# The last chunk's output in two halves, ahead of the chunks before it, in the drain of a memory stage

## The diff under test

The three drain steps are written out by hand, in another order. Chunk 7 (LAST) is worked in two halves of two batch rows, through o1 to o4, statistics, z, transposition, `ffn`, sum and store. Its hidden values take halves of two PSUM banks. Chunk 6 gets `ps_p[:, 0:2]`, which the state chain has left, for its product with w_o and for its `ffn`; chunk 7 keeps the old tiles and has a tile `ms_last` of its own for the mean squares. Chunk 7's o1 to o4 stand ahead of the statistics, z and `ffn` of chunks 5 and 6. The final store of chunk 7 is two transfers. The steps of the loop are the same, but in step 7 the sum and the statistics of chunk 5 move behind chunk 7's o1 and o2 on DVE.

```diff
-    STEPS = range(NM + 3)
+    LAST = NM - 1
+    HB = B // 2
+    STEPS = range(NM)
+    def part(tile, k):
+        return tile if k is None else tile[:, HB * k:HB * (k + 1)]
+    def upto(c, k):
+        return c + 1 + (k or 0)
+    def hidden_ps(k):
+        return split(bank[3][:]) if k is None else bank[3 - k][:, 0:HB * MC].rearrange("p (b n) -> p b n", b=HB)
+    def out_ps(c):
+        return m.ps_p[:, 0:2].rearrange("p k (a n) -> p k a n", a=2) if c == LAST - 1 else ps_o
+    def ffn_ps(c):
+        return m.ps_p[:, 0:2] if c == LAST - 1 else ps_g
+    def ms_of(c):
+        return ms_last if c == LAST else ms
...
+        store(LAST - 2)
+        store(LAST - 1)
+        for k in range(2):
+            sp.wait_ge(x4_ready, 2 * LAST + k + 1)
+            sp.dma_start(part(out_c[LAST], k), part(x_c[LAST], k)).then_inc(x4_out, 16)
...
+        def copy_zT(c, k=None):
+            act.wait_ge(zT_turned, upto(c, k))
+            if c > LAST - 2:
+                act.wait_ge(f_ready, 2 * c)
...
 on_tensor, behind the loop
+        o1(LAST, 0)
+        o1(LAST, 1)
+        o4(LAST - 1)
+        o2(LAST, 0)
+        o2(LAST, 1)
+        o3(LAST, 0)
+        o3(LAST, 1)
+        o4(LAST, 0)
+        o4(LAST, 1)
+        turn(LAST - 2)
+        ffn(LAST - 2)
+        turn(LAST - 1)
+        turn(LAST, 0)
+        ffn(LAST - 1)
+        turn(LAST, 1)
+        ffn(LAST, 0)
+        ffn(LAST, 1)
...
 on_gpsimd, behind the loop
+        scale_h(LAST, 0)
+        scale_h(LAST, 1)
+        bias_gate(LAST)
+        inverse_rms(LAST - 1)
+        deviation(LAST - 2)
+        inverse_rms(LAST)
+        deviation(LAST - 1)
+        deviation(LAST, 0)
+        deviation(LAST, 1)
...
 on_vector, behind the loop
+        o1(LAST, 0)
+        o1(LAST, 1)
+        o2(LAST, 0)
+        o2(LAST, 1)
+        add_output(LAST - 2)
+        statistics(LAST - 2)
+        scale_output(LAST - 1)
+        put_z(LAST - 2)
+        scale_output(LAST, 0)
+        add_output(LAST - 1)
+        lower_zT(LAST - 2)
+        statistics(LAST - 1)
+        scale_output(LAST, 1)
+        add_output(LAST, 0)
+        add_output(LAST, 1)
+        put_z(LAST - 1)
+        statistics(LAST, 0)
+        statistics(LAST, 1)
+        add_ffn(LAST - 2)
+        put_z(LAST, 0)
+        lower_zT(LAST - 1)
+        put_z(LAST, 1)
+        lower_zT(LAST, 0)
+        lower_zT(LAST, 1)
+        add_ffn(LAST - 1)
+        add_ffn(LAST, 0)
+        add_ffn(LAST, 1)
```

More of the change, by code:

```diff
@@ L1338, in remember @@
     zT, zT_lo = sb("zT", [P, CH, B * P]), sb("zT_lo", [P, CH, B * P])
-    norms, factor, ms = sb("norms", [P, 6, B]), sb("factor", [P, B]), sb("ms", [P, 3, B])
+    norms, factor = sb("norms", [P, 6, B]), sb("factor", [P, B])
+    ms, ms_last = sb("ms", [P, 3, B]), sb("ms_last", [P, 3, B])
     stats, mv, rstd, tmp = sb("stats", [P, B, 6]), sb("mv", [P, B, 2]), sb("rstd", [P, B]), sb("tmp", [P, B])
@@ L1370, in valid, with batches, turned_ps @@
         return 0 <= c < NM
-    STEPS = range(NM + 3)
+    LAST = NM - 1
[3 more added lines that the diff above has]
+        return tile if k is None else tile[:, HB * k:HB * (k + 1)]
+    def batches(k):
+        return range(B) if k is None else range(HB * k, HB * (k + 1))
+    def upto(c, k):
[8 more added lines that the diff above has]
+        return ms_last if c == LAST else ms
+    def turned_ps(c, k):
+        return ffn_ps(c) if k is None else ps_g[:, k].rearrange("p (g n) -> p g n", g=CH)
     def terms(name, c):
@@ L1416, in on_sync @@
                 store(c - 3)
-        sp.wait_ge(x4_out, 16 * NM)
+        store(LAST - 2)
[3 more added lines that the diff above has]
+            sp.dma_start(part(out_c[LAST], k), part(x_c[LAST], k)).then_inc(x4_out, 16)
+        sp.wait_ge(x4_out, 16 * (NM + 1))
     def on_tensor(pe):
@@ L1461, in c4, with o1 @@
                 ins.then_inc(st_ready, 1)
-        def o1(c):
+        def o1(c, k=None):
             s = c % 2
@@ L1467, in o1 @@
             pe.wait_ge(g_ready, 2 * c + 2)
[L1468 to L1471, removed]
+            for i, b in enumerate(batches(k)):
+                pe.matmul(hidden_ps(k)[:, i], g1[s][:, b].rearrange("p a n -> p (a n)"), G[s][:, b], start=True, stop=False)
+                ins = pe.matmul(hidden_ps(k)[:, i], ws1[s][:, b], aqb[s][:, b], start=False, stop=True)
@@ L1472, in o1 @@
             ins.then_inc(z2_ready, 1)
[L1474 to L1478, removed]
-            s = c % 2
[L1480 to L1485, removed]
-            ins.then_inc(r_ready, 1)
@@ L1488, in o4, with o2 @@
[L1488 to L1494, removed]
+        def o2(c, k=None):
+            pe.wait_ge(h_ready, upto(c, k))
+            for i, b in enumerate(batches(k)):
+                ins = pe.matmul(hidden_ps(k)[:, i], aF[c % 2][:, b], h[:, b], start=True, stop=True)
+            ins.then_inc(ah_ready, 1)
@@ new lines, in o3, with o4 @@
+        def o3(c, k=None):
+            s = c % 2
+            pe.wait_ge(G2_ready, upto(c, k))
+            pe.wait_ge(hab_ready, upto(c, k))
+            for i, b in enumerate(batches(k)):
+                pe.matmul(hidden_ps(k)[LO, i], g2[s][:, b, 0], G2[:, b], start=True, stop=False)
+                ins = pe.matmul(hidden_ps(k)[LO, i], ws2[s][:, b, 0:HALF], hab[:, b], start=False, stop=True)
+            ins.then_inc(r_ready, 1)
+        def o4(c, k=None):
+            pe.wait_ge(rF_ready, upto(c, k))
+            if c == LAST:
+                pe.wait_ge(gated, LAST - 1)
+            elif c < LAST - 1:
+                pe.wait_ge(gated, c)
+            for b in batches(k):
+                ins = pe.matmul(out_ps(c)[:, b // 2, b % 2], rF[:, b], w_o[:], start=True, stop=True)
+            ins.then_inc(o_ready, 1)
@@ L1495, in turn @@
+        def turn(c, k=None):
+            pe.wait_ge(zn_ready, upto(c, k))
             if c == 0:
@@ L1497, in turn, with ffn @@
                 pe.wait_ge(m.kv_taken, NCH)
-            pe.wait_ge(x4_ready, 2 * c)
+            if c == LAST - 1:
+                pe.wait_ge(gated, c + 1)
+            else:
+                pe.wait_ge(x4_ready, 2 * (c if c < LAST else LAST - 1))
             for g in range(CH):
-                for b in range(B):
-                    ins = pe.transpose(ps_g[:, g, cols(b, P)], z[:, b, g * P:(g + 1) * P], ident[:])
+                for i, b in enumerate(batches(k)):
+                    ins = pe.transpose(turned_ps(c, k)[:, g, cols(i, P)], z[:, b, g * P:(g + 1) * P], ident[:])
             ins.then_inc(zT_turned, 1)
[L1504 to L1508, removed]
+        def ffn(c, k=None):
+            pe.wait_ge(zT_ready, upto(c, k))
+            pe.wait_ge(zTlo_ready, upto(c, k))
+            for b in batches(k):
+                for j, rows_j in enumerate((zT, zT_lo)):
                     for g in range(CH):
-                        ins = pe.matmul(ps_g[:, b // 2, cols(b % 2, C)], r32(part[:, g, cols(b, P)]), r32(w_t[:, g]),
-                                        start=k == 0 and g == 0, stop=k == 1 and g == CH - 1)
+                        ins = pe.matmul(ffn_ps(c)[:, b // 2, cols(b % 2, C)], r32(rows_j[:, g, cols(b, P)]), r32(w_t[:, g]),
+                                        start=j == 0 and g == 0, stop=j == 1 and g == CH - 1)
                 if b % 2:
@@ L1525, in on_tensor @@
                 o1(c - 1)
-            if valid(c):
-                c2(c)
+            c2(c)
             if valid(c - 1):
                 o2(c - 1)
-            if valid(c):
-                c3(c)
+            c3(c)
             if valid(c - 3):
@@ L1535, in on_tensor @@
                 o3(c - 1)
-            if valid(c - 1) and not valid(c):
-                o4(c - 1)
             if valid(c - 3):
@@ L1542, in on_tensor @@
                 c1(c + 1)
-            if valid(c - 1) and valid(c):
-                o4(c - 1)
+                if valid(c - 1):
+                    o4(c - 1)
+        o1(LAST, 0)
[15 more added lines that the diff above has]
+        ffn(LAST, 1)
     def on_scalar(act):
@@ L1563, in c4, with sigmoid2, r_out, mean_squares @@
                 act.activation(state[1 - c % 2][:], split(bank[2 * j][:]), ACT.Copy).then_inc(ws_ready, 1)
[L1565 to L1574, removed]
-            if c:
[L1576 to L1583, removed]
+        def sigmoid2(c, k=None):
+            act.wait_ge(z2_ready, upto(c, k))
+            act.activation(part(sg2, k), hidden_ps(k), ACT.Sigmoid).then_inc(sg2_ready, 1)
+        def r_out(c, k=None):
+            act.wait_ge(r_ready, upto(c, k))
+            act.activation(part(rF[LO], k), hidden_ps(k)[LO], ACT.Copy).then_inc(rF_ready, 1)
+        def mean_squares(c, k=None):
+            act.wait_ge(o_ready, upto(c, k))
+            if c:
+                act.wait_ge(ms_ready, B * c + HB * (k or 0))
+            for b in batches(k):
+                act.activation(junk[:, b], out_ps(c)[:, b // 2, b % 2], ACT.Square, scale=C ** -0.5,
+                               accum_out=ms_of(c)[:, 0, b:b + 1]).then_inc(ms_ready, 1)
```

(108 more changed lines are left out.)

## What the kernel has to compute

```python
for c0 in range(0, S, CHUNK):                  # 8 chunks, one after the other
    g = _grad_fn(W_state, k[:, sl], v[:, sl]) * GRAD_SCALE
    g = g * jnp.minimum(MAX_GRAD_NORM / gn, 1.0)
    (S_state, W_state), Wtraj = jax.lax.scan(step, (S_state, W_state), xs)
    h = jax.nn.silu(jnp.einsum('btd,btod->bto', q[:, sl], W1t))
    outs.append(jnp.einsum('bto,btpo->btp', h, W2t))
out = retrieved @ Wo.T
out = out * jax.lax.rsqrt(jnp.mean(out * out, -1, keepdims=True) + EPS) * norm_g
return out * (hidden @ gW.T + gb)
...
x = x + _L0_attn_b_ref(_layernorm(x, axis=-1), ...)
x = x + _L0_ffn_ref(_layernorm(x, axis=-1), L0_ffn_weight)
```

## Baseline

| what | before |
|---|---|
| median of 3 runs (lowest to highest) | 1186.75 us (1185.11 to 1186.81) |
| the profiled execution | 1184.83 us, span 1182.4 us |
| granted TensorE clock, mean of the span | 0.952 |
| busy: PE, DVE, ACT, POOL | 91%, 85%, 68%, 19% of the span |
| end of the last DVE sum; end of the span | 1179.03 us; 1182.4 us |

### Profiler output for the unedited kernel

The page is one execution under the profiler, slowest core; times in us unless marked ns, Lnnn a source line. Parts: engine busy times, 40 slices in busy tenths (PEclk is TensorE's granted clock), DMA queues, the critical chain, the costliest instruction groups (busy, mean ns, idle before and its releaser), DMA issues. The chain is left out here.

```text
span 1182.4 us, 22162 instructions
## 1 busy us (share of the span) xinstructions
PE 1081.3 (91%) x8566; PEld 598.4 (51%) x8566; DVE 1006.6 (85%) x1591; ACT 804.2 (68%) x1628; POOL 229.2 (19%) x295
## 2 busy tenths in 40 slices
PE   5997799999999999999999999966999986989974
PEld 4884333333333333333333333345777755888864
DVE  7777999999999999999999999514799995488975
ACT  4461488888888888888888888931757673334431
POOL 6415100000000000000000000032333222556551
PEclk9997699999999999999999999988999996999996
DMA  7693313441442244134404400221233136433401
GB/s 270 155 353 132 55 28 58 65 61 25 73 66 46 40 73 65 32 54 65 65 22 72 73 20 12 74 82 58 63 125 136 67 122 179 131 112 100 131 19 53
DMA packets 87317, 101.56 MB, mean 86 GB/s; under 512 B 21868, under 2 KB 57196, under 8 KB 87212
## 3 DMA queue, kind: packets, MB, share of 16 engines
q1 hardware_dynamic: 86380, 98.56, 34.7%
q10 hardware_dynamic: 832, 1.58, 0.4%
HBM read 55.09 MB, written 43.88 MB: 84 GB/s over the span
## 5 line engine op out<-in xcount | busy, mean ns | idle before, releaser
L653 ACT ACTIVATE prob<-ps_s 128x512 f32<-128x512 f32 x1024 | 555.9, 597 | 114.6 <-PE ps_s L723 97.1
L674 DVE TENSOR_REDUCE maxes<-ps_m 128x2 f32<-128x1024 f32 x512 | 606.8, 1219 | 17.2 <-PE ps_m L712 13.7
L735 PE MATMUL ps_o<-prob,v_ones 128*32 128x256 f32 x4096 | 327.4, 391 | 7.8 <-issue 7.2
L723 PE MATMUL ps_s<-q_stack,k_stack 64*128 64x512 f32 x1024 | 261.5, 500 | 0.0
L712 PE MATMUL ps_m<-k_stack,q_stack 62*128 62x512 f32 x1024 | 218.9, 420 | 14.8 <-DVE maxes L674 11.1
L723 PEld LDWEIGHTS ps_s<-q_stack,k_stack 64*128 64x128 f32 x1024 | 99.5, 184 | 210.9 <-ACT prob L653 186.3
L735 PEld LDWEIGHTS ps_o<-prob,v_ones 128*32 128x32 f32 x4096 | 81.6, 108 | 192.1 <-issue 100.7
L712 PEld LDWEIGHTS ps_m<-k_stack,q_stack 62*128 62x128 f32 x1024 | 100.9, 192 | 31.6 <-DVE maxes L674 24.3
L615 POOL COPY v_ones<-v_all 128x512 f32<-128x512 f32 x16 | 9.9, 616 | 530.7 <-PE ps_o L735 530.7
L1103 DVE TENSOR_TENSOR x_all<-x_all,p_a 128x512 f32<-128x512 f32 x16 | 11.0, 685 | 49.9 <-PE p_a L1181 49.9
L69 DVE BATCH_NORM_STATS2 p_stats<-x_all 128x6 f32<-128x256 f32 x128 | 44.9, 413 | 6.1 <-DMA x_all<-in_x_dram 5.2
(11 more groups left out here) (244 smaller groups left out, 1473.5 us busy)
## 6 DMA issues: line engine op xcount, KB each, us to landing
qk_parts<-p_parts SPq DMA_DIRECT2D x32, 512.0 KB, 7.4
q_stack<-qk_parts SPq DMA_DIRECT2D x96, 128.0 KB, 4.7
k_stack<-qk_parts SPq DMA_DIRECT2D x96, 128.0 KB, 7.7
oT<-o_sb SPq DMA_DIRECT2D x32, 256.0 KB, 4.0
x_all<-in_x_dram SPq DMA_DIRECT2D x8, 512.0 KB, 9.9
heads<-oT SPq DMA_DIRECT2D x16, 256.0 KB
inverse<-inverse_sums SPq DMA_DIRECT2D x16, 256.0 KB
out_dram<-x_all SPq DMA_DIRECT2D x8, 512.0 KB, 3.3
```

The costliest lines, as they stand in the source:

```text
L653: act.activation(prob[at % P_RING][:, h], ps_s[:, (GH * at + h) % S_RING], ACT.Exp, scale=HD ** -0.5).then_inc(exp_done, 1)
L674: dve.tensor_reduce(maxes[:, i // 2, i % 2], ps_m[:, i % M_PAIRS], AX.X, ALU.max).then_inc(m_taken, 1)
L723: pe.matmul(ps_s[:, (GH * (UNITS * slot + KT * qc + kt) + h) % S_RING], r32(k_st[slot][rows, pair, kt * P:(kt + 1) * P]), r32(q_st[slot][r ...
L735: ins = pe.matmul(ps_o[32 * h:32 * h + 32, queries], v_st[slot][:, kt, h], prob[(UNITS * slot + KT * qc + kt) % P_RING][:, h, queries], st ...
```

## On the chip

Run time stayed within half a per cent, down by 0.46%.

| what | before | after |
|---|---|---|
| median, runs | 1186.90 us, 9 | 1181.77 us, 9 |
| ratio to before, 95% interval | | 0.9954, 0.9939 to 0.997 |
| the profiled execution's span | 1182.4 us | 1180.2 us |
| drain: start of the last gradient write to end of the last DVE sum | 44.46 us | 38.19 us |
| from the last sum to the end of the span | 3.37 us | 3.67 us |

The account below looks back on a forecast made before the run. The prediction took one chunk's chain through all engines as the bound. The last sum at 1173.5 instead of 1179.0 us gives 5.5, the halved store 0.3: 5.8 off 1186.75, so 1180.9 us, range 1177.5 to 1184.3.

Parts of the forecast that it names:

- DVE's fixed order: In the drain, DVE's order decides when the pieces of chunks 5, 6 and 7 run, with chunk 6's low part near 1164 us.
- chunk 6's feed-forward product: In the drain, this product costs 3.77 us at the lower clock and ends near 1167.5 us.
- the start of chunk 7's gating: In the drain, chunk 7's first gating starts at about 1148.5 us, against 1162.3 before.
- the end of chunk 6's z: On DVE in the drain, z of chunk 6 ends near 1158 us, after its statistics near 1155.
- chunk 7's feed-forward product in two halves: At the drain's end, the two halves of the product take 3.8 us.
- a clock that stays high to the end: On PE in the drain, the clock stays high to the end, saving about 3 us more.
- the halved last store: After the last sum, storing chunk 7 in two transfers may give 0.3 us more.
- The other side that I named: In the drain, chunk 7 waits in DVE's order while PE clocks lower: about 1188 us; chance of slower 0.03.

## Review

### Why the prediction was right about the time, and which of its terms were not

The forecast was 1180.9 us, with a range of 1177.5 to 1184.3; the kernel took 1181.77 us against 1186.90. The drain, below, is the time from the start of DVE's last write of gradients to the end of its last sum.

**The main cause.** Before, the drain was three passes of one chunk's chain through all engines, 12.1 us apart, with chunk 7's gating only 27.7 us after its gradients. The change puts chunk 7's memory answer and gating under the waits of chunks 5 and 6, 14.9 us after the gradients, and works its last steps in halves, so that PE, ACT and DVE overlap inside the chunk. The drain fell from 44.5 to 38.2 us. Two runs divide this. With the new order and its accumulators but chunk 7 whole, the drain took 41.3 us and the kernel 1183.80. With the halves alone in the old order, the drain took 42.3 us and the kernel 1183.18. Of the time from the gradients to the end of the span, each brings about 3 us alone (3.1 and 3.0) and both together 6.0; neither is the whole cause.

**Own accumulators.** The change also gave chunk 6 its own PSUM tile for the product with w_o. The forecast put no price on it. With the one old accumulator for the product with w_o, all else as changed, the drain took 41.7 us and the kernel 1184.23: without the second tile, more than half of the drain's gain is lost. About half of that loss is the clock's: after 4.17 us of waiting PE ran the eight matmuls of chunk 7's product in 3.75 us instead of 1.99. The order has little worth of its own: in that run it was no faster than the halves alone in the old order (1184.23 against 1183.18 us, drains of 41.7 and 42.3).

**DVE's order as the limit.** The forecast said that DVE's fixed order of the pieces of chunks 5, 6 and 7 sets the times up to chunk 6's feed-forward product. That was right. From the gradients on I had put the start of chunk 7's gating at 13.9 us, the end of chunk 6's z at 23.4 and of its product at 32.9; they came at 14.9, 24.4 and 33.6. Between 1144.5 and 1168.7 us of the span DVE was busy 22.0 of 24.1 us.

**The missed start.** The first gating of chunk 7 came 1.0 us late, by a collision that the forecast left out. Moving chunk 7's answer forward put GpSimd's 2.35 us of gate bias beside DVE's sum of chunk 5. The sum took 2.72 us instead of 1.23, until 1.1 us after GpSimd's instruction had ended. With the bias cut to a sixteenth of its columns the sum took 1.22 us, the gating started at 13.4 us, and the drain took 36.8 us. The Trainium skill, page "SBUF — State Buffer", section "SBUF: two separate sides", says that a DVE operation with two SBUF inputs and a GpSimd operation that reads SBUF exclude each other for a whole instruction. The trace agrees: the sum held by GpSimd until 1146.95 us ended at 1148.04, and the next small GpSimd addition, 0.20 us elsewhere, took 1.18 us until the sum was over.

**The last product.** The forecast's term for chunk 7's feed-forward product in two halves, 3.8 us at the lower clock, was wrong: they took 2.1. The window from 1167 to 1172 us had PE busy 4.83 of 5.00 us at a granted clock of 0.52, near 1.2 GHz; then, from 1172 to 1176.5, it was 1.00, which is 2.4 GHz. With chunk 7 whole, PE stood idle 2.67 us ahead of the product, and it took 3.6 us. With the halves alone in the old order it took 3.75 us. In all three kernels with both the new order and the halves it took 2.1 to 2.2. The Trainium skill, page "TensorE: Matmul & The Clock Gate", section "What's actually happening", says that the clock follows how busy the array has been lately; the trace agrees. The forecast had a clock that stays high to the end only as a side case, worth about 3 us; the clock rose for the last product alone, and that gave about 1.7.

**The last store.** The forecast's gain of 0.3 us from the halved last store was wrong too: the last sum to the end of the span took 3.67 us instead of 3.37. Chunk 6's sum now comes just ahead of chunk 7's, so chunk 6's 512 KB and two transfers of 256 KB queue up. The DMA rate of the changed kernel from 1150 to 1181 us, in 40 equal slices, shows them as one block at the end:

```profile
GB/s 0 11 0 0 0 0 0 0 0 0 0 0 0 0 0 0 0 0 0 0 0 0 307 347 23 0 0 0 0 0 0 0 0 24 344 341 344 301 0 0
```

With the halves in the old order, where chunk 6's store was long done, the same interval took 2.57 us.

**Why the sum still came close.** It was in part luck. Chunk 6's product ended 0.7 us later than forecast: the collision cost 1.4 to 1.5 us, and the other steps up to there were 0.7 to 0.8 us shorter than I had put them. From that product to the last sum it took 4.6 us instead of 6.0: 1.7 less for the last product, 0.3 more for the rest. The store took back 0.6. The errors cancel to within 0.2 us: by the traces the time to the end of the span fell by 6.0 us, against a forecast of 5.8; by the medians the kernel gained 5.1, with an interval of 3.6 to 7.2. The other side that I named, PE at the lower clock from the start of the drain, did not come: 1.00 was granted from 1141.2 to 1150 us. Of it only the low clock of the middle came, 0.61 from 1150 to 1156 us and 0.54 from 1156 to 1162, and the sum had chunk 6's product at the lower clock.

### What to carry to other kernels

When a software pipeline drains, look at the newest item's chain first: every wait of the older items is room for it, and each PSUM tile that an older item still holds is a wait to remove before the order pays. Cut the last item into pieces as well; each was worth about 3 us here, but with the shared tile kept the new order brought nothing over the pieces alone. Then look at what the moved work now meets: a GpSimd instruction beside a two-input DVE sum, and a store that lines up behind the one before it.

### What the runs showed of the hardware

The collision of GpSimd and DVE works both ways and is no slowdown in proportion: a DVE sum of 128x1024 took 2.72 us beside GpSimd and 1.22 without. It took 2.83 and 1.83 us in two other kernels, where it started earlier and later beside the same instruction, and in all three it ended 1.1 us after GpSimd was done, which is nearly its whole time alone. A GpSimd addition of 128x4 took 1.18 us instead of 0.20 while that sum ran.

The granted clock decided more than expected in a stretch of small work: eight matmuls of the product with w_o took 1.99 us without a gap ahead of them and 3.75 us after 4.17 us of idle time. In the kernel before they took 1.97 us behind gaps of 2.3 and 2.4 us, while chunk 7's feed-forward product, in the run with chunk 7 whole, ran at the lower clock behind 2.67 us.
